# A graph kernel's second convolution: all 26 columns of a block by gather, none by one-hot sums

**Trace summary.** One profiled execution on the slowest core, in us unless ns is written; L12 is line 12 of the kernel. 1 busy time (PEld: TensorE's weight loads), 2 busy tenths in 40 slices (PEclk: granted clock), 3 DMA queues, 4 the chain that ended last, 5 costly groups with the idle time before them and its releaser, 6 DMA issues. The chain is left out here.

```text
span 9876.0 us, 142892 instructions
## 1 busy us (share of the span) xinstructions
PE 7950.6 (81%) x39042; PEld 4016.9 (41%) x39042; DVE 7937.2 (80%) x14574; ACT 2979.3 (30%) x5491; POOL 6731.6 (68%) x6345
## 2 busy tenths in 40 slices
PE   2899983999999628888888888388888888888884
PEld 2455541444444315555555555133333333333332
DVE  8766663888888649898988999388888888888887
ACT  8566650111111112222222222022222222222223
POOL 0577775566666667777777776477777777777775
PEclk9999995888888759999999999688888888888887
DMA  2222221111111111111111110122222222222224
GB/s 82 53 59 59 59 53 28 40 41 41 41 41 41 30 15 18 17 16 16 17 17 17 17 17 14 22 68 68 68 68 68 68 68 68 68 68 68 68 68 125
DMA packets 465107, 463.98 MB, mean 47 GB/s; under 512 B 176369, under 2 KB 364040, under 8 KB 464137
## 3 DMA queue, kind: packets, MB, share of 16 engines
q1 hardware_dynamic: 267401, 342.32, 10.8%
q0 software_dynamic: 197504, 119.78, 8.0%
HBM read 226.11 MB, written 235.54 MB: 47 GB/s over the span
## 5 line engine op out<-in xcount | busy, mean ns | idle before, releaser
L2049 POOL DMA_INDIRECT attn_got<-tab,attn_line x1760 | 2018.9, 1147 | 608.3 <-issue 496.0
L1583 POOL DMA_INDIRECT sheaf_got<-tab,sheaf_idx x1612 | 1847.5, 1146 | 722.8 <-issue 478.0
L1639 PE MATMUL sheaf_acc<-sheaf_hot_hi,sheaf_wide 128*128 128x392 bf16 x9672 | 1914.4, 347 | 307.3 <-DVE sheaf_hot_hi L1803 306.6
L2110 PE MATMUL attn_q<-attn_X,ident 128*128 128x512 f32 x3520 | 1786.9, 654 | 1.2 <-DVE attn_X L2275 1.2
L1639 PEld LDWEIGHTS sheaf_acc<-sheaf_hot_hi,sheaf_wide 128*128 128x128 bf16 x9672 | 957.5, 107 | 1081.6 <-issue 616.1
L1212 POOL DMA_INDIRECT nnconv_got<-tab,nnconv_idx x1116 | 1061.0, 951 | 370.2 <-issue 321.3
L2110 PEld LDWEIGHTS attn_q<-attn_X,ident 128*128 128x128 f32 x3520 | 701.6, 210 | 1136.8 <-issue 1136.8
L2243 DVE TENSOR_TENSOR attn_T<-attn_w,attn_got 128x1024 f32<-128x1024 f32 x880 | 1034.8, 1217 | 124.9 <-PE attn_w L2101 65.5
L704 POOL DMA_INDIRECT gcn_got<-tab,gcn_idx x868 | 852.5, 982 | 308.0 <-issue 258.7
L787 PE MATMUL gcn_acc<-gcn_hot,pieces 128*128 128x512 bf16 x3906 | 916.3, 392 | 57.8 <-DVE gcn_hot L724 52.9
L1803 DVE TENSOR_SCALAR sheaf_hot_hi<-sheaf_number,src_hi 128x784 bf16<-128x784 f16 x1612 | 700.5, 435 | 148.5 <-issue 89.1
(11 more groups left out here) (448 smaller groups left out, 12156.5 us busy)
## 6 DMA issues: line engine op xcount, KB each, us to landing
states<-attn_S SPq DMA_DIRECT2D x110, 1024.0 KB, 4.2
states<-attn_S SPq DMA_DIRECT2D x110, 512.0 KB, 3.0
attn_got<-tab,attn_line POOLq DMA_INDIRECT x1760, 2.4
sheaf_got<-tab,sheaf_idx POOLq DMA_INDIRECT x1612
gcn_key<-src_key SPq DMA_DIRECT2D x62, 384.0 KB, 3.9
gcn_blk<-src_blk SPq DMA_DIRECT2D x62, 384.0 KB, 4.5
nnconv_got<-tab,nnconv_idx POOLq DMA_INDIRECT x1116
nnconv_key<-src_key SPq DMA_DIRECT2D x62, 256.0 KB
```

Source lines behind the costliest of these rows:

```text
L1583: e.indirect_dma_start(out=got[at.b][:, j, D:D + T2], out_offset=None, in_=tab[2], in_offset=indices(idx[at.b], j)).then_inc(s_got[j // JH ...
L1639: mm = e.matmul(pacc[k][:, 0:HH], wide[at.b][half][:, part, col, :], hot_hi[(at.b * J + j) % NR][:, k * HH:(k + 1) * HH], start=False, sto ...
L2049: e.indirect_dma_start(out=got[at.b][:, 4 * q + n, :], out_offset=None, in_=tab[3], in_offset=indices(ids[:, q, n, :], D + 2)).then_inc(s_ ...
L2110: e.matmul(to, ident[:, :], X[:, q, :, n, :], start=n == 0, stop=False)
```

**Old kernel.**

- median of the timed runs: 9,875.07 us
- the profiled execution's own time: 9,877.79 us
- its span: 9,876.0 us
- TensorE busy, whole span: 7,950.6 us (81%)
- VectorE busy, whole span: 7,937.2 us (80%)
- GpSimd busy, whole span: 6,731.6 us (68%)
- from 1,690 to 3,400 us: TensorE busy: 1,576.41 us
- the same: VectorE busy: 1,491.82 us
- the same: GpSimd busy: 1,068.33 us
- the same: ScalarE busy: 286.88 us
- the same: granted TensorE clock, share of full: 0.81

**Computes.**

```python
def _L1_gnn_ref(h, efeat, src, dst, W1, b1, W2, b2, bias, gamma, beta):
    ...
    w = jax.nn.relu(efeat @ W1 + b1) @ W2 + b2
    w = w.reshape(E, IN_DIM, OUT_DIM)                  # a 16 x 16 matrix for each edge
    msg = jnp.einsum('ei,eio->eo', h[src], w)          # with the features of its source node
    agg = jax.ops.segment_sum(msg, dst, num_segments=N)
    ...
```

**Patch.** In the second convolution all 26 columns of a block are gathered, and `chosen`, `summed`, `mask`, `picked` and `moved` are gone, with their tiles and the loads of node keys. GpSimd's copy of the block's indices becomes a copy by ScalarE (`rows_of`), which runs ahead of the hidden layer of the same block. The hidden layer of the next block is spread over groups 2 to 5. The stage before no longer splits the features into three pieces for this convolution.

```diff
--- before.py
+++ after.py
@@ norm_and_table, the stage before @@
-                        if k in (0, 1):
-
-                            whole = row if k == 0 else h
+                        if k == 0:
+
+                            whole = row
                             ch.to(e.tensor_copy(pieces[:, 0, 0:C, :], whole[:, :, :]))
...
@@ the second convolution @@
-        GN = 2
-        JN = J - GN * GW
...
-            idx = [sbl(f"idx{b}", [P, JN], I32) for b in range(2)]
+            idx = [sbl(f"idx{b}", [P, J], I32) for b in range(2)]
...
                 @block.gpsimd
                 def _(e):
                     def gather(at):
+                        turn_wait(e, s_idx, at.of(1, 1))
                         if at.k >= 2:
-                            e.wait_ge(s_run[at.b], at.half(1, 0))
-                        e.tensor_copy(idx[at.b][:, :], srci[:, bass.ds(at.of(J, 0), JN)]).then_inc(s_idx, 1)
-                        turn_wait(e, s_idx, at.of(1, 1))
-                        for j in range(JN):
+                            turn_wait(e, s_run[at.b], at.half(1, 0))
+                        for j in range(J):
                             e.indirect_dma_start(out=got[at.b][:, j, :], out_offset=None, in_=tab[1],
                                                  in_offset=indices(idx[at.b], j)).then_inc(s_got[at.b], 16)
...
                 @block.tensor
...
                     def step(at):
                         nxt = at.plus(1)
-                        more = at.k < NB - 1
-                        for g in range(NG - 1):
+                        for g in range(NG):
                             matrices(at, g)
-                            if more and g in (1, 3):
-                                summed(nxt, g // 2)
-                        if more:
-                            hidden(nxt, 0)
-                            picked(nxt, 0)
-                            hidden(nxt, 1)
-                        matrices(at, NG - 1)
-                        if more:
-                            picked(nxt, 1)
-                            for q in range(2, QT):
-                                hidden(nxt, q)
+                            if at.k < NB - 1 and g >= NG - 1 - QT and g < NG - 1:
+                                hidden(nxt, g - (NG - 1 - QT))
...
                 @block.scalar
...
-                    def moved(at, g):
...
+                    def rows_of(at):
+                        if at.k >= 2:
+                            e.wait_ge(s_got[at.b], at.half(16 * J, 0))
+                        e.copy(idx[at.b][:, :], srci[:, at.cols()]).then_inc(s_idx, 1)
...
                     def step(at):
+                        rows_of(at)
                         for q in range(QT):
                             rectified(at, q)
-                            if q < GN:
-                                moved(at, q)
...
                 @block.vector
...
-                    def chosen(at, g):
...
-                    def mask(at, g):
...
                     def times(at, g):
...
                         if g == 0:
-                            e.wait_ge(s_got[at.b], at.half(16 * JN, 16 * JN))
-                            e.wait_ge(s_moved, at.of(GN, GN + 2))
+                            e.wait_ge(s_got[at.b], at.half(16 * J, 16 * J))
...
                     def step(at):
...
                             for g in pair:
                                 added[g] = total(at, g)
-                            if more and pair[0] in (0, 2):
-                                ahead(at.plus(1), pair[0] // 2)
```

More of the change, by code:

```diff
@@ L1139, in gnn_kernel @@
             run = [sbl(f"run{b}", [P, J, D]) for b in range(2)]
[L1140 to L1144, removed]
             banks = ExitStack()
             pt = [ps(f"nnconv_t{q}", [P, 512], banks) for q in range(2)]
-            pacc = ps("nnconv_acc", [P, 512], banks)
-            psel = ps("nnconv_sel", [P, 512], banks)
             pw = [ps(f"nnconv_w{q}", [P, 1024], banks) for q in range(2)]
-            s_v, s_w, s_one, s_relu, s_msg, s_hot, s_acc, s_mask, s_sel, s_moved, s_idx = seml(
-                "v", "w", "one", "relu", "msg", "hot", "acc", "mask", "sel", "moved", "idx")
+            s_v, s_w, s_one, s_relu, s_msg, s_idx = seml("v", "w", "one", "relu", "msg", "idx")
             s_t, s_edge = (seml(f"{n}_even", f"{n}_odd") for n in ("t", "edge"))
-            s_ef, s_rows, s_got, s_run, s_st, s_kept = (
-                seml(f"{n}0", f"{n}1") for n in ("ef", "rows", "got", "run", "st", "kept"))
+            s_ef, s_got, s_run, s_st, s_kept = (
+                seml(f"{n}0", f"{n}1") for n in ("ef", "got", "run", "st", "kept"))
             run_rows = runs[1].rearrange("(p l) f -> p l f", p=P)
@@ L1165, in _ @@
                         e.dma_start(W2[half * H1:(half + 1) * H1, :], a["L1_W2_oi"]).then_inc(s_w, 16)
-                    for b in range(NBLK):
-                        e.dma_start(pick2[b * D:(b + 1) * D, D:],
-                                    a["L1_gnn_b2"].rearrange("k (i o) -> (k i) o", i=D)).then_inc(s_w, 16)
                     def load_ef(at):
@@ L1173, in load_ef @@
                             e.dma_start(ef[at.b][lane[t], :, :], cols[:, t, :, :]).then_inc(s_ef[at.b], 16)
[L1175 to L1180, removed]
                     def step(at):
-                        if at.k < NB - 2:
-                            turn_wait(e, s_mask, at.of(GN, GN + 1))
-                            load_rows(at.plus(2))
                         if at.k < NB - 3:
@@ L1195, in _ @@
                     for b in range(2):
-                        load_rows(At(b))
                         load_ef(At(b))
@@ L1218, in _ @@
                 def _(e):
-                    e.wait_ge(s_w, 16 * (6 + NBLK))
-                    e.sem_inc(s_acc, 2)
-                    e.sem_inc(s_sel, 2)
+                    e.wait_ge(s_w, 16 * 6)
                     def hidden(at, q):
@@ L1245, in matrices @@
                             mm[t].then_inc(s_edge[t], 1)
[L1247 to L1269, removed]
@@ L1282, in step @@
-                        matrices(at, NG - 1)
-                        if more:
-                            picked(nxt, 1)
-                            for q in range(2, QT):
-                                hidden(nxt, q)
+                            if at.k < NB - 1 and g >= NG - 1 - QT and g < NG - 1:
+                                hidden(nxt, g - (NG - 1 - QT))
                     for q in range(QT):
                         hidden(At(0), q)
-                    for g in range(GN):
-                        summed(At(0), g)
-                        picked(At(0), g)
@@ L1298, in _ @@
                     e.sem_inc(s_relu, 2)
-                    e.sem_inc(s_moved, 2)
-                    def moved(at, g):
[L1302 to L1307, removed]
+                    def rows_of(at):
+                        if at.k >= 2:
+                            e.wait_ge(s_got[at.b], at.half(16 * J, 0))
+                        e.copy(idx[at.b][:, :], srci[:, at.cols()]).then_inc(s_idx, 1)
                     def rectified(at, q):
@@ L1315, in step @@
                     def step(at):
+                        rows_of(at)
                         for q in range(QT):
                             rectified(at, q)
-                            if q < GN:
-                                moved(at, q)
[L1321 to L1324, removed]
+                    step(At(0))
                     step(At(1))
@@ L1335, in _ @@
                     ch.do(e.memset(W1[:, :], 0.0))
-                    ch.do(e.tensor_copy(pick2[:, 0:D], pick[:, :]))
                     for b in range(2):
@@ L1342, in _ @@
                     e.sem_inc(s_msg, 2)
-                    e.sem_inc(s_mask, 1)
-                    def chosen(at, g):
[L1347 to L1353, removed]
-                    def mask(at, g):
[L1357 to L1366, removed]
-                            chosen(at.plus(1), g)
                     def times(at, g):
@@ L1406, in step @@
                         ch.tell(s_run[at.b])
-                    for g in range(GN):
-                        chosen(At(0), g)
-                    for g in range(GN):
-                        ahead(At(0), g)
                     walk(e, NB, step, ch, D + NG + 1)
```

**Predicted.** GpSimd's gathers were taken to bound the second convolution: 1,687 + 2,015 + 12 + 22 = 3,736 us, 340 us more than before. Predicted 10,212 us, 8 in 10 between 10,180 and 10,255 us; slower 0.97.

**Effect.** Slower: a run takes 4.2% more time than it did.

| | before | after |
|---|---|---|
| median of the timed runs, us (8 runs each) | 9,874.33 (9,867.75 to 9,877.09) | 10,285.85 (10,278.7 to 10,291.35) |
| ratio to before, 95% interval | | 1.0417 (1.0406 to 1.0429) |
| the profiled execution's own time, us | 9,877.79 | 10,280.65 |
| its span, us | 9,876.0 | 10,278.9 |

The kernel is 411.5 us slower, and the profiled spans differ by 403 us. The trace after puts 328 us of them into the second convolution, as forecast within 12 us, and 78 us into the third layer (the stage whose tiles are called sheaf), whose code the change does not touch.

The account below looks back on a forecast made before the run.

Parts of the forecast that it names:

- 340 us more: Second convolution: the stage ends near 3,736 us, where before the scan brought it to about 3,396 us.
- the wait that ends last would turn from TensorE to GpSimd: Second convolution, each block: computing takes about 20 us, GpSimd's 26 gathers 32.5 us, run back to back with nothing hiding them.
- 1,612 gathers at 1.25 us, 2,015 us: Second convolution: 62 blocks of 26 gathers on GpSimd, 0.95 us of work and 0.30 us of issue each.
- 0.2 us for two waits at each block's turn: Between blocks on GpSimd: the copy of indices leaves but two waits stay, 12 us over 62 blocks.
- A start 3 us later: First gather of the second convolution: waits for ScalarE's copy behind VectorE's clearing of buffers, so 1,683.6 us becomes about 1,687.
- a block computes in some 20 us: Second convolution without one-hot sums: VectorE keeps products and reductions, some 16 us a block, and the scan behind them.
- The landing and the last block, 22 us: End of the second convolution: behind the last gather come its landing, 2 us, and one block, 20 us.
- The strongest way to another end: Second convolution: without VectorE's 16-bit comparisons a gather comes every 1.05 us, stage as before, 9,870 us; chance of same 0.01.
- the later stages are untouched: Stages behind the second convolution: the change adds no time there.

**Why the kernel became slower, and where the forecast missed.**

The main cause: the second convolution now gathers 26 columns a block on GpSimd instead of 18, at 1.251 us each, and nothing hides them. A block takes 32.5 us instead of 27.1 us, and the stage 328 us more. With 22 gathers a block, the last four columns left out and the rest as changed, the stage lost 314 us again; with 18, nothing being gathered in place of the one-hot work, a block took 23.7 us. The second cause, 78 us, lies in the third layer, whose code is the same: the change shortens VectorE's program ahead of it by 90 instructions, and that layer's loop needs one more instruction fetch in each turn, for which VectorE stops in all turns but the first. With 90 idle clears on VectorE put in ahead of that layer the changed kernel took 10,203 us instead of 10,286 us; the kernel before with 166 such clears took 9,951 us instead of 9,879 us. That the place of VectorE's code is the cause is shown by these two; that VectorE waits there for the fetch is read from the times of the fetches: one starts within 1.1 us of the start of each of the 27 added stops.

The forecast was 10,212 us with a range of 10,180 to 10,255 us; 10,286 us was measured. (The forecast's own terms, 9,875 us and 340 us more, make 10,215 us.) Point by point:

- That the wait that ends last would turn from TensorE to GpSimd: right. VectorE waits for landing gathers in each of the 62 blocks, 623 us in all, and from its first gather on GpSimd has no idle time but the 0.3 us between gathers.
- 1,612 gathers at 1.25 us, 2,015 us: right. They took 1.251 us each.
- 0.2 us for two waits at each block's turn, 12 us in all: wrong, it is nothing. In the block that was looked at, ScalarE's copy of indices is done 14 us, and the scan that frees the buffer 8 us, before GpSimd asks, and the first gather of a block follows at the same 0.30 us as any other.
- A start 3 us later: the first gather began 4.7 us later, behind ScalarE's copy as forecast.
- That a block computes in some 20 us, by estimate: low, and without effect. In one block 22.9 us lie between VectorE's first product and the end of its scan, waits for TensorE included, beside 32.5 us of gathers.
- The landing and the last block, 22 us: from the last gather's start at 3,703.5 us, the last sum began 17.5 us later and a scan of 3 us followed. The stage as a whole was forecast 340 us longer and is 328 us longer.
- The strongest way to another end, that VectorE's 16-bit comparisons stretch the gathers beside them: it did not happen. The median of a gather in this stage is 947 ns with and without them.
- That the later stages are untouched, a term put at nothing because their code is the same: this step failed, and it alone takes the result out of the range. With VectorE's program filled up to its old length the kernel took 10,203 us, inside it. The instructions of the third layer are the same, but their place in VectorE's program is not. Before, VectorE stops once in a turn of the loop, at the jump back, for 3.2 to 3.5 us, waiting for no semaphore; after, it stops again 3 us later for 0.75 to 1.79 us, 36.0 us in all, TensorE then waits for VectorE, VectorE for TensorE's sums, and the granted clock falls from 0.93 to 0.90 of full. 77.9 us over the 27 turns that follow a jump back are 2.9 us a turn. The instruction queue shows it: 28 more fetches of 8,192 bytes in the layer, as many as the loop has turns.

TensorE's clock played no part in the second convolution. TensorE waits for VectorE there, which waits for gathers; the granted clock falls from 0.81 to 0.54, that is mostly to the lower level of 1.2 GHz, a matmul of the edge matrices takes 652 ns instead of 475 ns, and the time follows the number of gathers all the same: with 22 of them a block, at a granted clock of 0.55, a block took 27.5 us.

The Trainium skill, on its page "Runtime: NRT & Kernel Launch" (section "Instruction fetch mechanics"), says that a taken branch whose target is not in the two pages held forces a fetch before the engine can go on. The one stop a turn before the change agrees with that: it stands at the jump back of the loop, and a fetch starts some 1 us into each. The second stop stands some 3 us behind the first, in code without a jump. The same section calls the crossing from one refill to the next mostly hidden, with refills of 16 KiB or 256 instructions. In the loop's first turn, entered without a jump, a fetch at that place indeed stopped nothing; in the 27 turns behind a jump it stopped VectorE for 0.75 to 1.79 us each, and there the measurement decides. The fetches here are of 8,192 bytes each.

What stays open is which offsets of that loop are good: two were measured, 90 instructions apart, and no others.

**What to carry to other kernels.**

When work moves to an engine that issues at a fixed rate, its count times that rate is a floor for the stage: here 27.1 us of a block hold 27.1 / 1.25 = 21.7 gathers, so 26 could not be hidden. Nor would 22 have gained anything: with 22 gathered and nothing put in place of the other four columns a block took 27.5 us, and the kernel 9,894 us (9,879 us before). No split between 18 and 22 was run. A change of one stage can move the loops of every later stage in an engine's program, so compare the later stages too, and where an untouched one differs, look for idle time under "issue" at a fixed place of the loop and count the instruction fetches. To judge a change by itself, fill up the engine's program to its old length at a place where the engine idles.

**What was not expected of the hardware.**

Gathers of 128 rows of 128 bytes are issued very regularly in this stage: 1.251 us from one to the next over 1,612 of them, and 1.25 us within a block whether 18, 22 or 26 make one, with VectorE busy for 87% of the stretch before or 56% after (1,491.82 of 1,710 us, 1,161.79 of 2,070 us). The rate is the stage's own: in the third layer of the kernel before, GpSimd's gathers have a median of 1,054 ns and a maximum of 1,802 ns, where these have 947 ns and 1,357 ns; no run here shows why. The place of one engine's code was worth 3% of a stage of 2,637 us, and came out alike in two different kernels: 77.9 us and 79.3 us. A fetch at the same place stopped nothing in the one turn that no jump preceded.
